# A decoder layer in fp32 on one core: attention state computed per head, and attention rows transposed one step earlier in tiles 0 to 6

**Trace summary.** How to read it: one execution, slowest core, us unless ns; L and a number is a source line. 1 busy time by engine, 2 the same in 40 slices (tenths; PEclk the granted TensorE clock), 3 DMA queues, 4 the chain that set the end, 5 groups by cost and what they waited for, 6 DMA issues and landing times.

```text
span 1065.0 us, 14055 instructions
## 1 busy us (share of the span) xinstructions
PE 988.7 (93%) x5422; PEld 775.6 (73%) x5432; DVE 721.2 (68%) x1166; ACT 405.0 (38%) x623; POOL 303.5 (29%) x245
## 2 busy tenths in 40 slices
PE   5899899999999589999999999999999999999996
PEld 3677676777777357777777778768777777788885
DVE  7566887886878678486659768647958765555433
ACT  5234433444434334444442525342444444222231
POOL 4368885453354102011321101322200132000031
PEclk9899999999999789999999999999999999999999
DMA  8136774210020172344451434381343445153421
GB/s 285 65 115 211 269 232 156 83 36 21 30 71 31 48 274 94 129 163 167 169 203 40 168 132 150 119 317 39 119 143 143 149 152 180 40 198 125 173 71 58
DMA packets 47857, 142.92 MB, mean 134 GB/s; under 512 B 3624, under 2 KB 14632, under 8 KB 42160
## 3 DMA queue, kind: packets, MB, share of 16 engines
q1 hardware_dynamic: 28720, 118.71, 31.1%
q10 hardware_dynamic: 19072, 23.32, 6.9%
HBM read 114.63 MB, written 27.39 MB: 133 GB/s over the span
## 4 chain that ended last, share of the span: by engine, by line
PE 45%; DVE 13%; ACT 3%; issue 2%; DMA 2%; POOL 1%; DVEq 0%; ACTq 0%
PE f_h L107 7%; PE f_h L108 7%; PE f_h L109 7%; PE f_h L2238 4%; PE f_y L107 3%; PE f_y L109 3%; PE f_y L108 3%; DMA f_down_raw<-in_down_stream 2%; DVE f_work L1971 2%; PE f_y L2435 1%; POOL weights L1554 1%; DVE f_q_mem L1991 1%; DVE f_row_max L2041 1%; PE f_z_sum L107 1%; DVE f_umT_lo L1917 1%
## 5 line engine op out<-in xcount | busy, mean ns | idle before, releaser
L107 PE MATMUL f_h<-f_xT_hi,f_up 128*128 128x512 f32 x352 | 139.6, 397 | 0.0
L108 PE MATMUL f_h<-f_xT_hi,f_up 128*128 128x512 f32 x352 | 137.9, 392 | 0.0
L109 PE MATMUL f_h<-f_xT_lo,f_up 128*128 128x512 f32 x352 | 137.2, 390 | 0.0
L1543 POOL TENSOR_TENSOR f_down_lo<-f_down_raw,f_down_hi 128x512 fp32r<-128x512 f32 x44 | 60.3, 1370 | 236.9 <-ACT f_down_hi L1595 236.9
L107 PE MATMUL ring<-w_hi,xT_hi 128*128 128x512 f32 x256 | 109.6, 428 | 12.7 <-DVE w_lo L731 11.4
L1757 ACT ACTIVATE f_work<-f_h 128x512 f32<-128x512 f32 x88 | 52.5, 596 | 176.4 <-PE f_h L2238 117.2
L1554 POOL TENSOR_TENSOR weights<-weights,f_rows 128x512 f32<-128x512 f32 (+1 forms) x24 | 32.6, 1389 | 282.0 <-ACT f_rows L1680 183.6
L1963 DVE TENSOR_TENSOR f_work<-f_work,f_weightT 128x512 f32<-128x512 f32 x88 | 64.6, 734 | 68.8 <-ACT f_work L1757 68.4
L1971 DVE TENSOR_TENSOR f_work<-f_h,f_work 128x512 f32<-128x512 f32 x88 | 60.8, 691 | 67.0 <-PE f_h L109 60.8
L109 PE MATMUL ring<-w_lo,xT_hi 128*128 128x512 f32 x256 | 102.8, 401 | 0.0
L108 PE MATMUL ring<-w_hi,xT_lo 128*128 128x512 f32 x256 | 102.6, 401 | 0.0
(11 more groups left out here) (335 smaller groups left out, 2181.9 us busy)
## 6 DMA issues: line engine op xcount, KB each, us to landing
f_up<-up_scratch SPq DMA_DIRECT2D x44, 1408.0 KB, 6.1
f_down_raw<-in_down_stream ACTq DMA_DIRECT2D x44, 256.0 KB, 3.6
x_tok<-x_scratch SPq DMA_DIRECT2D x7, 1024.0 KB, 9.2
scaled_w<-in_up_stream SPq DMA_DIRECT2D x6, 704.0 KB, 5.6
up_scratch<-q_mem SPq DMA_DIRECT2D x6, 704.0 KB, 6.2
up_scratch<-scaled_w SPq DMA_DIRECT2D x6, 704.0 KB, 5.1
x_tok<-in_x SPq DMA_DIRECT2D x4, 1024.0 KB, 5.5
out<-x_tok SPq DMA_DIRECT2D x8, 512.0 KB, 3.1
```

The costliest lines, as they stand in the source:

```text
L107: pe.matmul(out, lhs_hi, rhs_hi, start=start, stop=False)
L108: pe.matmul(out, lhs_lo, rhs_hi, start=False, stop=False)
L109: return pe.matmul(out, lhs_hi, rhs_lo, start=False, stop=stop)
L1543: pool.tensor_tensor(down_lo[:, f % DOWNS, :], down_raw[:, f % DOWNS, :], down_hi[:, f % DOWNS, :].bitcast(F32), ALU.subtract).then_inc(do ...
```

**Timings so far.**

| | us |
|---|---|
| three runs | 1065.48, 1068.80, 1068.85 |
| median | 1068.8 |
| profiled execution | 1066.8 |
| its span on the core | 1065.0 |
| PE busy in the span | 988.7 |
| DVE busy | 721.2 |
| ACT busy | 405.0 |
| POOL busy | 303.5 |

**Reference program.**

```python
q = elu(rope(x @ Wq.T + bq)) + 1;  k = elu(rope(x @ Wk.T + bk)) + 1
v = x @ Wv.T + bv;                 g = sigmoid(x @ Wg.T + bg)
for each chunk of 64 rows, per head:
    S = S + k.T @ v          # 32 x 32 state, kept from chunk to chunk
    Z = Z + k.sum(rows)
    out = g * (q @ S) / (q @ Z + 1e-6)
x = layernorm(x + out @ Wo.T + bo)
```

**Change tried.** There are two parts. First, the state is updated head by head: each of the 16 heads has its own matmul, 32 columns of k features against 33 columns of v, and the four heads j of a group i go to the partitions 32j to 32j+31, that is to four quarters of the array's columns. The state takes 132 columns of PSUM instead of 264. A call of `update_state` has 16 matmuls of 64 rows by 32 columns. `mask_state` reads each 33-column block twice, by a stride of zero, and multiplies by the same mask, so that `s_bd` holds what it held before.

Second, in tiles 0 to 6 the transposes of the attention rows stand behind the projection of k, in front of that of v; their PSUM bank moves in the ring accordingly. On ACT `attT_hi` moves ahead of the first `exponential` and of `v_out`, and on DVE `attT_lo` ahead of `rotated_sum(g+1, 1)`. In tiles 7 to 15 that order stays.

```diff
--- before.py
+++ after.py
@@ -58,20 +58,23 @@
 }
 
 
+
+LIGHT = 7
+
+
 def ring_order():
 
     order = [("tile", 0, item) for item in (PQ, PK, PV, PG)]
     for g in range(TILES):
         following = (lambda item: [("tile", g + 1, item)]) if g + 1 < TILES else (lambda item: [])
-        sections = ([("tile", g, QT)], following(PQ), following(PK), following(PV),
-                    [("tile", g, AT)] + following(PG), [("tile", g, OUT)])
+        transposed = [("tile", g, AT)]
+        light = g < LIGHT
+        sections = ([("tile", g, QT)], following(PQ), following(PK) + (transposed if light else []), following(PV),
+                    (transposed if not light else []) + following(PG), [("tile", g, OUT)])
         for n, items in enumerate(sections):
             order += items + [("expert",) + item for item in EXPERT_BESIDE.get((g, n), [])]
     return order
 
-
-
-LIGHT = 7
 
 PLACES = {key: n for n, key in enumerate(ring_order())}
 
@@ -687,6 +690,7 @@
                     scales_row(1)
                     transposed_out(1, 1)
                 if g < LIGHT:
+                    attT_hi(g)
                     exponential(g + 1, 0)
                 if more:
                     v_out(g + 1)
@@ -696,7 +700,8 @@
                     transposed_out(0, 0)
                 if g == 12:
                     channel_rows(1)
-                attT_hi(g)
+                if g >= LIGHT:
+                    attT_hi(g)
                 if g < LIGHT:
                     exponential(g + 1, 1)
                 elif more:
@@ -785,8 +790,11 @@
                 dve.wait_ge(s_updated, 2 * g + c + 1)
                 if 2 * g:
                     dve.wait_ge(num_ready, 2 * g)
-                dve.tensor_tensor(s_bd[:, c, :, :], s_ps[:, 0:NG * PAIR].rearrange("p (g n) -> p g n", g=NG),
-                                  mask[:, :].unsqueeze(1).to_broadcast([P, NG, PAIR]), ALU.mult).then_inc(s_masked, 1)
+                dve.tensor_tensor(s_bd[:, c, :, :].rearrange("p g (h e) -> p g h e", h=2),
+                                  s_ps[:, 0:NG * E1].rearrange("p (g e) -> p g e", g=NG).unsqueeze(2)
+                                  .to_broadcast([P, NG, 2, E1]),
+                                  mask[:, :].rearrange("p (h e) -> p h e", h=2).unsqueeze(1)
+                                  .to_broadcast([P, NG, 2, E1]), ALU.mult).then_inc(s_masked, 1)
 
             def attend(g):
                 dve.wait_ge(num_ready, 2 * g + 2)
@@ -1003,13 +1011,13 @@
                 attend(g)
                 if has_next(g):
                     rotated_sum(g + 1, 0)
-                if g < LIGHT:
-                    rotated_sum(g + 1, 1)
                 if g == 10:
                     linear_out(0, (0,))
                 if g == 14:
                     linear_out(1, (0,))
                 attT_lo(g)
+                if g < LIGHT:
+                    rotated_sum(g + 1, 1)
                 if g == 6:
                     channel_top(0, 1)
                 if g == 11:
@@ -1079,11 +1087,10 @@
                     pe.wait_ge(s_masked, 2 * g + c)
                 rows_c = slice(c * CS, (c + 1) * CS)
                 for i in range(NG):
-                    for r in range(2):
-                        pair = 4 * i + 2 * r
-                        last = pe.matmul(s_ps[64 * r:64 * (r + 1), i * PAIR:(i + 1) * PAIR],
-                                         feat[rows_c, D + pair * DK:D + (pair + 2) * DK],
-                                         v_ext[rows_c, g % 2, pair:pair + 2, :].rearrange("p h e -> p (h e)"),
+                    for j in range(GH):
+                        h = GH * i + j
+                        last = pe.matmul(s_ps[DK * j:DK * (j + 1), i * E1:(i + 1) * E1],
+                                         feat[rows_c, D + h * DK:D + (h + 1) * DK], v_ext[rows_c, g % 2, h, :],
                                          start=in_batch(g) == 0 and c == 0 and i == 0, stop=True,
                                          skip_group_check=True)
                 last.then_inc(s_updated, 1)
@@ -1211,6 +1218,8 @@
                     project(g + 1, PK)
                 if g >= LIGHT:
                     numerators(g)
+                else:
+                    att_transposed(g)
                 if g == 7:
                     channel_rows(0)
                 if g == 10:
@@ -1227,7 +1236,8 @@
                     linear(0, 0)
                 if g == 14:
                     linear(1, 0)
-                att_transposed(g)
+                if g >= LIGHT:
+                    att_transposed(g)
                 if more:
                     project(g + 1, PG)
                 if g == 10:
```

**Outcome.** New time over old: 0.990, so faster.

| | before | after |
|---|---|---|
| median us (runs) | 1068.82 (4) | 1055.18 (4) |
| lowest to highest | 1065.48 to 1069.12 | 1053.87 to 1060.12 |
| profiled execution | 1066.8 | 1054.4 |
| its span | 1065.0 | 1052.6 |

The time after is 0.990 of the time before (95% interval 0.988 to 0.992). The forecast was 1056.0.

The account below looks back on a forecast made before the run. PE, busy 93% of the span, was taken as the bound, with its returning wait for attT_lo. Gains of 9.2 (tiles 0 to 6) and 2.2 (tiles 7 to 15) gave 1055.4, set at 1056 us; range 1050 to 1065.

Parts of the forecast that it names:

- The update: State update on PE: 32 matmuls in 8 rounds of 28 to 31 ns instead of 58, 0.22 us less per update.
- rival (b): Update on PE: four column parts sharing rows do not overlap, 0.93 us instead of 0.46; about 1073 us, chance 0.14.
- Held updates: Updates on PE that wait for features: no gain counted, bounds -0.22 and +0.46 us.
- The output's wait: PE, output projection: wait for attT_lo goes, 1.85 us in tile 3; features become the update's wait, about 0.5 us.
- The ordinary tile: Tiles 1, 2 and 3: 1.24 us from the order, with features ending 0.60 earlier, plus 0.22 from an update; 1.46 each.
- rival (c): Tiles 1 to 5: weight stream or POOL sets the pace, 0.5 us gained instead of 1.4; about 1061 us, chance 0.13.
- Tile 4: Second update waits for the mask behind variance on DVE, taking back 0.22 us; gain 1.2.
- Tile 0: Early transposes give 0.94 us; two updates, partly at the low clock, bring the gain to 1.4 together.
- Tile 5: PE gets an added wait of 0.6 us before the transposes, covered but for a little by the tile's spare; gain 1.4.
- rival (d): Attention product comes after the keys in every tile and PE waits there, 0.6 us each; about 1058 us, chance 0.05.
- Tile 6: DVE is the bound: 0.60 us from attT_lo leaving its place plus 0.22 from one update; gain 0.8.
- Tiles 7 to 15: Second updates 2.0 us, early-queued first updates 0.9, less 0.7 where DVE is late; gain 2.2.

Follow-up runs that it names:

- third experiment: Kernel after with the update's two loops exchanged, so four matmuls (eight records) in a row go to the same quarter of the array; 1075.69 us in one run.
- second experiment: Kernel after with the pair update of before, so only the new order of tiles 0 to 6 acts; 1070.71 us against 1066.62 before, ratio 1.003.
- fourth: Kernel after with POOL's split_up working on one column of each piece instead of up to 512; 1045.19 us in one run.
- eighth experiment: Kernel after with q's cosine product for tiles 1 to 7 on DVE and POOL's residual between its two rotations; 1052.37 us, ratio 0.987 to before.
- seventh experiment: Kernel after with the mask of chunk 0 ahead of variance at a batch's end and normalise in the next tile; 1052.16 us, ratio 0.987 to before.
- fifth experiment: Kernel after with the pair update and the new order in tiles 0 to 5 alone, tile 6 as before; 1063.65 us against 1066.01 before, ratio 1.000.
- first experiment: Kernel before with the update by heads and its mask alone, in the old order; 1059.07 us against 1066.62 before, ratio 0.994.
- sixth kernel: Kernel after with each load of the weight stream bringing half of its columns; 1054.33 us in one run.
- tenth: Kernel after with the moved mask and normalise, the moved cosine product and residual, and tile 6 in the old order; 1051.82 us, ratio 0.987 to before.
- ninth: Kernel after with the moved mask and normalise and the moved cosine product and residual together; 1051.41 us, ratio 0.986 to before.
- eleventh: Kernel after again, unchanged, timed on another chip; 1054.39 us against 1065.49 before, ratio 0.989.
- second set: Six runs of the kernel after, unchanged, on another chip; 1054.39 us against 1065.49 before, ratio 0.989.

**Why the prediction was right in the sum, and where its terms were not.**

**The update: right.** It has 32 records in 0.46 us where 0.68 stood before. The own duration of the last matmul is 0.193 after and 0.218 before, so a round is (0.46 - 0.19) / 8 = 34 ns on the mean, where I reckoned 28 to 31, and half of 58 is 29. Two things the trace of before had left open are settled. Four column parts on one row group overlap: the third experiment takes a part of the overlap away and shows its price. And a round of 33 columns with 32 weight columns is shorter than one of 66 with 64; which of the two halvings does it is not shown. The Trainium skill (TensorEngine Tiling (Array Packing), Instruction Overhead) puts the latency of one column level with that of 60. The duration of one matmul, 0.193 against 0.218 us, does not speak against that; the pace of the rounds, 34 ns against 58, does not follow it. The rule of the Trainium skill at rival (b) (TensorE: Matmul & The Clock Gate, Part 3, The mechanism), taken at its word, is not what these rows show either. Held updates, for which I counted nothing, are as short as the others: the row at 89.39 took 0.46 right behind a wait.

**The output's wait goes, and the features come next: right.** No output waits for `attT_lo` in tiles 1 to 5; the 1.4 that is left is one wait in another place. The new wait is 1.07, where I had said about 0.5. The second experiment shows part two alone with the same wait of 1.07 in front of the update.

**The ordinary tile, 1.46 forecast, 1.03 measured: one term fell.** I let the features end 0.60 earlier because `attT_lo` leaves its place in front of them. It left, and they began earlier, but they did not end earlier: from the start of the second rotated sum to the end of the features it is 7.99 us before (106.19 to 114.18) and 8.01 after (100.28 to 108.29). What is left of the sum is 0.64 + 0.22; the 0.22 of the held update, which I had put at nothing, makes it 1.08. The step that failed took DVE's durations as fixed and its queue as the bound. Its operations with both operands in SBUF mostly take 1.66 to 1.79 as long as POOL works and 0.68 to 0.70 else, so they end with POOL's queue. POOL begins its splits right behind the rotation in either order (at 106.12 and 100.20), and from there to the end of the split of x it takes 7.5 us in both. `attT_lo`, which POOL does not slow, had cost nothing in its old place. The fourth and the eighth experiment show it from two sides: with POOL's work taken out, or with the residual moved, the features end earlier and the tile shrinks to 17.6 and 18.2. This could have been read beforehand: the earlier trace rows has a rotated product of 1.76, and the two features at 2.87 cannot be two of the 1.78 that the row at 92.35 shows. The POOL half of rival (c) was the mechanism here; it was priced at a gain of 0.5 a tile, and 1.03 lies midway between that and 1.46.

**Tile 4, 1.2 forecast, 0.21 measured: the same step, and the mask.** I let the wait for the mask take back 0.22. The chain from the features over `variance` to the mask is as long as before (the second update starts 4.12 us after the end of the features before, 4.11 after), so the second update moves only as far as the end of the features does, and that hardly moves. The 0.64 that the first update gains is lost in the wait, which my sum left out. The wait grew from 1.15 to 1.96. The seventh experiment takes the mask out of that chain and the tile gives 1.71.

**Tile 0, 1.4 forecast, 3.31 measured: the clock.** Half of that tile ran at the low clock, and I took the length of that stretch as given. It got shorter. The windows show it, of the kernel before first and then of the kernel after:

```profile
30.00:41.00 11.00, 10.37 (x82) 7.58 (x82) 1.94 (x4) 2.12 (x4) 0.28 (x1) 0.53 0.20 82
41.00:54.00 13.00, 12.21 (x55) 9.72 (x56) 9.27 (x14) 3.95 (x7) 7.90 (x7) 1.00 0.07 21
```

```profile
30.00:37.00 7.00, 6.44 (x78) 4.73 (x79) 1.86 (x4) 1.44 (x3) 0.00 (x0) 0.52 0.29 114
37.00:54.00 17.00, 17.00 (x167) 13.45 (x166) 11.47 (x18) 5.16 (x9) 8.41 (x7) 1.00 0.06 17
```

The stretch at 1.2 GHz is 10.2 us before and 6.8 after; work done in the 3.4 us between at half the rate is 1.7 us, which with the 1.4 makes 3.1. Two kernels with part two and the pair update have either length: with 6.8 the tile took 19.61 (second experiment), with 10.2 it took 22.36 (fifth). The third kernel has both parts and 10.2 us there, the first has part one alone and 6.8, and the fourth, seventh and eighth have 3.4. So neither part decides that length, and the 1.7 us are luck of the two profiled executions as far as these traces tell. The tile's gain without the clock, 0.75 in the fifth, is near the term I had for part two there, 0.94.

**Tile 5, 1.4 forecast, 1.02 measured.** The added wait is there: 0.47 us in front of the transposes, 0.6 in the prediction. Its cover held; the rest is again the features' 0.6, less the 0.22 of the held update. In no other of tiles 0 to 6 do the transposes wait for the product, so rival (d) is out too.

```profile
137.96 0.66 PE L1119 MATMUL ring<-ident,att 128*128 128x128 f32 x4 [0.47 <-DVE att L822]
```

**Tile 6, 0.8 forecast, 1.38 measured.** Here DVE is the bound. The two updates give 0.44 (21.91 in the first experiment, 22.35 before), where I counted one. From the start of the second rotated sum to the end of the features it is 10.89 us before and 9.95 after: `attT_lo` left with its 0.60, as forecast, and the two features are 0.32 shorter.

```profile
175.68 2.67 DVE L780 SCALAR_TENSOR_TENSOR feat<-rot_a,rot_b 128x512 f32<-128x512 f32 x2
```

```profile
166.92 2.35 DVE L785 SCALAR_TENSOR_TENSOR feat<-rot_a,rot_b 128x512 f32<-128x512 f32 x2
```

The order alone does not bring that. In the second experiment it gave nothing in this tile (22.34): the two features took 3.00 there, and the reduction in front of them waited 0.20 for its load. What sets the features' length in this tile was not tried.

**Tiles 7 to 15, 2.2 forecast, 2.1 measured: right by two errors.** Tile 7 loses 1.22 (20.82 to 22.04) with a new stretch at 1.2 GHz, 3.4 us from 169.9; without one, in the first and the sixth kernel, it takes 20.62:

```profile
169.00:191.00 22.00, 20.70 (x182) 16.46 (x183) 14.36 (x27) 8.31 (x13) 9.08 (x8) 0.92 0.13 46
```

The other eight gain 3.3 (2.1 and the 1.2), more than I took. In tiles 9, 10, 11, 14 and 15 both updates count (0.41 to 0.56 a tile, against 0.44 for two). Tile 12 gives 0.53, and there the kernel before has a stretch of 3.4 us at 1.2 GHz that the kernel after has not; with both parts and such a stretch it gives nothing (21.27 in the sixth kernel, 21.27 before).

**The stretch in tile 7: open.** Ahead of it PE had waited 0.95 us for `top` up to 167.06 and 1.06 for the features up to 169.37. The sixth kernel has the same waits there, 0.95 and 1.06, and no stretch:

```profile
169.00:191.00 22.00, 20.59 (x218) 16.59 (x219) 15.78 (x28) 9.13 (x16) 9.19 (x8) 1.00 0.13 46
```

It lasts 3.4 us in the kernel after and in the seventh, eighth and tenth kernels, 6.8 in the ninth and the eleventh, 10.2 in the second and third, and is absent in before and in the first, fourth, fifth and sixth. The kernel after showed 3.4 in one execution and 6.8 in another, on another chip. What starts it is not settled: not the order of tile 6, and not the waits of PE alone.

So the sum came out right because the terms that were too large (the ordinary tiles, tile 4, tile 7's clock: 4 x 0.4, 1.0, 1.2) met terms that were too small (tile 0's clock 1.9, tile 6 0.6, the updates of tiles 7 to 15, 1.1). The range was wide enough for either to come alone. The bounds of the clock, 1.7 us more or less, were about right for one stretch, but at least four differ here: tiles 0, 7 and 12 and the mixture. Over the runs the clock evens out: in the second set the mean granted clock is 0.980 in both kernels, and the medians differ by 11.1 (10.0 to 13.5 by the interval), beside the 11.4 of the sum. So the sum about holds without the clock's luck, but not by its own terms: of what the features and the mask did not give (4 x 0.4 and 1.0), the updates and tile 6 make up some half (0.7 behind tile 6, once the clock of tiles 7 and 12 is taken out, and 0.6).

**What to carry to other kernels.**

When a product that needs only 32 x 33 blocks is spread over four column parts, issue the parts in turn: 32 records took 0.46 us in that order, and 0.88 in the other. Before moving an operation of DVE into another place, look at what POOL does there at that time, and take its duration from a row with the same neighbour; an operation that seems to be in the way may cost nothing there. When a wait is taken from PE, read the clock of the stretches behind it in both traces before the difference is put down to the edit.

**What the runs showed of the hardware.**

- An operation of DVE with two operands of 128x512 fp32 in SBUF took 0.68 to 0.70 us alone and mostly 1.66 to 1.79 beside POOL's operations on two such operands (1.17 for the first feature at 111.31 before); with one operand in PSUM (`attT_lo`) it stayed at 0.68.
- fp32 matmuls of 64 rows by 32 columns on four column parts start 8.5 ns apart on the mean when the parts alternate and 22 to 23 ns apart when they do not, with a duration of 0.193 us each (the median, in both).
- The same program can show a stretch at 1.2 GHz of 3.4 or of 6.8 us in the same place in two executions (after and eleventh kernel, tile 7), and a kernel that differs by half of a transfer had none there (sixth).
